# Expert stages: an early list in three parts a body, and another order of the first turns and products

### What is the reference?

```python
def _moe(x, Wg, W1, b1, W2, b2):
    S, B, _ = x.shape
    xf = x.reshape(S * B, D)                  # D = 128
    logits = xf @ Wg.T
    idx = jnp.argmax(logits, axis=-1)
    out = jnp.zeros_like(xf)
    for e in range(E):                        # E = 8
        m = (idx == e)[:, None].astype(xf.dtype)
        h = jax.nn.relu(xf @ W1[e] + b1[e])   # 128 -> 512
        out = out + m * (h @ W2[e] + b2[e])   # 512 -> 128
    return out.reshape(S, B, D)
y = _layer_norm(x + _mha(x, Wqkv, bqkv, Wo, bo), g1, be1)
z = _layer_norm(y + _moe(y, Wg, W1, b1, W2, b2), g2, be2)
x = x + _L0_ffn_ref(_layernorm(x, axis=-1), ...)   # twice, with other layers between
```

### What was edited?

Three things are changed in each of the two expert stages. The early list's parts are issued three in a body of VectorE, from the pair after the ninth on, and no longer two. The first tile's turn is issued in the last body of the attention block's TensorE program, ahead of the last rank product, with one filler product behind it where two stood. The second tile's turn is issued behind the first tile's products and no longer ahead of them, and the two filler products ahead of it are gone.

```diff
@@ attention_block, tensor
                         if i == PAIRS + 6:
-                            spin(pe, AV, 2)
+                            first_turn(pe, n)
+                            spin(pe, bank[5], 1)
@@ attention_block, vector
                     if has(13):
                         p = i - 13
-                        early_list(dve, n, 2 * (p - K_SEEN))
+                        early_list(dve, n, 3 * (p - K_SEEN))
...
-                        early_list(dve, n, 2 * (p - K_SEEN) + 1)
+                        early_list(dve, n, 3 * (p - K_SEEN) + 1)
...
+                    if has(13):
+                        early_list(dve, n, 3 * (i - 13 - K_SEEN) + 2)
                     if has(11):
@@ new function
+        def first_turn(pe, n):
+
+            if n == 0:
+                pe.wait_ge(hat_kept, N_F)
+            pe.wait_ge(loaded[0], times(0, ZS, n) + 16)
+            after(pe, e_s["zt"], 2 * n * ET)
+            nc.tensor.transpose(bank[0][:, 0:P], zs(0)[:, 0:D], ident[:, :]).then_inc(e_s["turned"], 1)
@@ experts, tensor
-                    if has(0):
-                        if isinstance(i, int) and i == 1:
-                            spin(pe, bank[5], 2)
+                    first = isinstance(i, int) and i < 2
+
+                    def turn_next():
+
                         pe.wait_ge(loaded[s % ZS], lap(0) * 16 + (times(s % ZS, ZS, n) + 16))
                         after(pe, g["zt"], 2 * (o + i))
                         nc.tensor.transpose(TB[:, 0:P], zs(s % ZS)[:, 0:D], ident[:, :]).then_inc(g["turned"], 1)
+                    if has(0) and not first:
+                        turn_next()
                     if has(1):
...
+                    if has(0) and first and i > 0:
+                        turn_next()
                     if has(2):
```

### Where does the old version spend its time?

How to read it: one execution, slowest core, us unless ns; L and a number is a source line. 1 busy time by engine, 2 the same in 40 slices (tenths; PEclk the granted TensorE clock), 3 DMA queues, 4 the chain that set the end, 5 groups by cost and what they waited for, 6 DMA issues and landing times.

```text
span 615.2 us, 18556 instructions
## 1 busy us (share of the span) xinstructions
PE 577.1 (94%) x5660; PEld 502.4 (82%) x5660; DVE 451.5 (73%) x2195; ACT 419.2 (68%) x1066; POOL 364.2 (59%) x524
## 2 busy tenths in 40 slices
PE   8999999996999979999998999999989998999993
PEld 5889999973788759999995878888768876899992
DVE  2676778965788977999973555555568887898994
ACT  3577787988889647788854355445488964777881
POOL 4456668999066674788862222232205777477886
PEclk8999999998999988999999999999999999999998
DMA  5872000113144472433214000000014445233320
GB/s 138 243 275 72 2 10 18 36 36 113 43 124 143 142 245 71 122 102 94 74 47 116 11 27 19 19 19 27 28 39 124 142 135 162 65 97 90 97 78 25
DMA packets 59486, 53.36 MB, mean 87 GB/s; under 512 B 9372, under 2 KB 53829, under 8 KB 59069
## 3 DMA queue, kind: packets, MB, share of 16 engines
q1 hardware_dynamic: 52442, 35.67, 21.1%
q0 software_dynamic: 5568, 12.96, 6.2%
q10 hardware_dynamic: 1378, 3.55, 1.5%
HBM read 30.81 MB, written 19.83 MB: 82 GB/s over the span
## 4 chain that ended last, share of the span: by engine, by line
PE 63%; DVE 11%; POOL 9%; issue 8%; ACT 3%; DMA 3%; DVEq 1%; ACTq 1%; POOLq 0%; SPq 0%
POOL x_dram L1552 5%; PE wide L1798 5%; PE bank L1782 5%; PE wide L1767 5%; PE wide L653 4%; PE bank L1604 4%; PE wide L1276 2%; PE bank L1247 2%; PE wide L697 2%; PE bank L706 2%; PE wide L1277 2%; POOL rstd L1545 2%; PE wide L1615 2%; PE wide L670 2%; PE wide L1303 2%
## 5 line engine op out<-in xcount | busy, mean ns | idle before, releaser
L1604 PE MATMUL bank<-zt,late 128*128 128x128 f32 x624 | 86.5, 281 | 2.7 <-DVE room_f L1673 2.6
L1505 POOL DMA_INDIRECT sorted_dram<-rows_e,pos x64 | 64.1, 1001 | 32.2 <-issue 31.3
L1604 PEld LDWEIGHTS bank<-zt,late 128*128 128x128 f32 x624 | 78.5, 196 | 4.5 <-DVE room_f L1673 4.1
L1748 POOL TENSOR_TENSOR rstd<-var_m,half_neg 128x4 f32<-128x4 f32 (+1 forms) x20 | 17.7, 887 | 93.7 <-DVE var_m L1892 93.7
L1545 POOL TENSOR_TENSOR rstd<-var_e,half_neg 128x1 f32<-128x1 f32 x78 | 53.9, 691 | 19.1 <-DVE var_e L1682 17.0
L1615 PE MATMUL wide<-late,room_f 128*128 128x128 f32 x416 | 55.1, 275 | 0.0
L1630 ACT ACTIVATE late<-we 128x512 f32 x80 | 50.4, 631 | 6.2 <-issue 2.3
L1615 PEld LDWEIGHTS wide<-late,room_f 128*128 128x128 f32 x416 | 50.6, 192 | 0.4 <-issue 0.4
L1552 POOL DMA_INDIRECT out<-xout,dest x39 | 40.2, 1031 | 12.4 <-issue 11.9
L1498 POOL TENSOR_TENSOR rstd<-var_m,half_neg 128x2 f32<-128x2 f32 x32 | 23.0, 719 | 39.3 <-DVE var_m L1395 38.3
L1552 POOL DMA_INDIRECT x_dram<-xout,dest x39 | 40.1, 1029 | 9.0 <-issue 9.0
(11 more groups left out here) (332 smaller groups left out, 1781.7 us busy)
## 6 DMA issues: line engine op xcount, KB each, us to landing
rows_e<-sorted_dram SPq DMA_DIRECT2D x78, 128.5 KB, 2.1
we<-L_ffn_W SPq DMA_DIRECT2D x16, 256.0 KB
early<-late SPq DMA_DIRECT2D x128, 32.0 KB
rows_e<-y_dram SPq DMA_DIRECT2D x32, 128.0 KB
sorted_dram<-L_attn_a_x ACTq DMA_DIRECT2D x2, 1028.0 KB
y_dram<-grams SPq DMA_DIRECT2D x16, 128.0 KB, 1.8
y_dram<-att_t SPq DMA_DIRECT2D x16, 128.0 KB, 1.8
xa<-x_dram SPq DMA_DIRECT2D x3, 640.0 KB, 6.4
```

What stands on the lines that cost most here:

```text
L1505: nc.gpsimd.indirect_dma_start(sorted_dram[n][:, :], bass.IndirectOffsetOnAxis(ap=pos[:, p % 3, t:t + 1], axis=0), pay[:, p % PAYS, t, :], ...
L1604: last = nc.tensor.matmul(to[:, (m % 2) * P:(m % 2 + 1) * P], we_t[:, c1, m * P:(m + 1) * P], zt[:, c1, 0, 0:P], start=True, stop=True)
```

### How fast was the old version?

| what | value |
|---|---|
| median of 3 runs (lowest to highest) | 617.38 us (616.07 to 619.98) |
| the profiled execution's own time, and its span | 616.96 us, 615.2 us |
| TensorE busy, share of the span | 577.1 us, 94% |
| VectorE, ScalarE, GpSimd busy | 451.5, 419.2, 364.2 us |
| first-layer products of both expert stages (L1604) | 624 matmuls, 86.5 us |
| second-layer products (L1615) | 416 matmuls in the largest group, 55.1 us |
| early turns (L1594) | 78, first at 229.0 us, last at 599.4 us |

### Faster or slower?

New time over old: 1.007, so slower.

The kernel after takes 623.82 us (median of 7 runs, 620.73 to 624.84), the kernel before 618.42 us beside it (7 runs, 615.55 to 620.41): ratio 1.007, 95% interval 1.0044 to 1.0096, slower by some 4.3 us (the two medians lie 5.4 us apart; the ratio and its interval decide). The profiled execution took 623.89 us, its span is 622.2 us, 7.0 us more than before.

A forecast was written before the change was run, and what follows sets the result against it. TensorE was taken to bound the stages where the change acts, waiting at their starts and then without gaps, so start gains carry to the end: 617.4 - 2 x 0.5 = 616.4 us, range 614.4 to 618.4 us.

The forecast's parts named there:

- The list would be ready about 3.5 us sooner: Early list on VectorE: finished one body sooner, so the nine loads, issued from 222.25 us, start sooner.
- The first products would start 2 us sooner: Start of first expert stage: first products right behind the totals, near 229.1 us, 2.0 us earlier.
- The second stage would have the same shape: Second expert stage, first products at 522.24 us of 1.92 us: again 0.5 us gained.
- Most of it would be given back: Behind the second turn: ScalarE's copy, relu and second copy, some 1.1 us; second tile's products at 232.8, not 233.35 us.
- This gap would leave the clock as it was: About 1.2 us gap behind the second turn: central forecast charged no later clock rise, keeping 0.5 us gained per stage.
- the strongest way to slower: Stage starts: clock may rise later, two product groups at 1.9 not 1.1 us; 2 x 1.6 us more.
- the 619.6 us: Kernel time if the slower clock held in both stages; over 1% slower was given chance 0.03.
- The list was work moved, not removed: Early list work in VectorE's attention bodies: only moved earlier, no gain of its own.

The follow-up runs named there:

- the fifth run: The whole change once more, against the kernel before: 624.35 us, ratio 1.008 (1.0048 to 1.0111).

### Why was the prediction wrong?

The prediction was 616.4 us, 1 us faster; measured were 623.82 us beside 618.42 us, ratio 1.007. (A turn is the transpose of a tile of rows, a group the four products of one layer on one tile. A body is one pass of the attention block's pipeline, with one rank product, which ranks its tokens; the expert stage starts behind the last of them. The list says which rows the first tiles hold.)

The main cause: the second tile's turn was put behind the first tile's products. TensorE then stands idle for 1.08 us until ScalarE has done its copies, and stays at half clock for two to three product groups longer (1.9 us and not 1.06 us each) in both stages. The first tile's second-layer products took 1.9 us in all six profiled stage starts with this gap and 1.06 or 1.07 us in all ten without it. Undoing it gives the time back, in three comparisons: with the second turn ahead again, all else as after, the kernel went from ratios of 1.007 and 1.008 to 1.0016; with only the gap filled, to 1.0012; and with the list in two parts, undoing the order moved it from 1.0033 to 0.9962, 0.7% or 4.4 us. The second cause is the list in three parts a body: put back to two it moved the ratio from 1.007 and 1.008 to 1.0033, and from 1.0016 to 0.9962 where the order was undone too, 2.3 to 3.3 us. With both undone the kernel is faster than before (617.07 us, 0.9962, interval 0.9938 to 0.9986).

Point by point:

- The list would be ready about 3.5 us sooner, so that the first turn need not wait for its load. Right in its effect: the loads were issued from 220.32 us and not 222.25 us, and the first turn did not wait.
- The first products would start 2 us sooner, near 229.1 us. Behind the last rank product they did in the first stage (1.72 us behind it and not 3.89 us), and by half of that in the second (1.73 and not 2.81 us). That is the gain that stays with both costs undone. In the program's own time they did not: they started at 231.25 us, before at 231.13 us, since the last rank product itself came 2.3 us later.
- The second stage would have the same shape. It did not: before, its last rank product ran at full clock (0.40 us, against 0.61 us in the first stage). Counted from the last rank product, the second tile's products came 0.8 us sooner in the first stage and 0.4 us later in the second, where 0.5 us sooner was forecast for each.
- Most of it would be given back through ScalarE's chain behind the second turn. Right: the gap was foreseen at about 1.2 us and measured 1.08 us in both stages.
- This gap would leave the clock as it was, and 0.5 us a stage would remain. This step failed. That the clock might rise later was named as the strongest way to slower, at 1.6 us a stage, but the 619.6 us that it gave were left outside the range. It happened in both stages, and from the second tile's products to the fourth tile's it cost 2.45 us (6.75 for 4.30 us) and 2.25 us (6.32 for 4.07 us), since the third tile's products were slow too (1.91 us in the first stage, 1.51 us in the second, for 1.06).
- The list was work moved, not removed, and was therefore put at nothing. This step failed too. It went from bodies in which VectorE waits for GpSimd anyway into bodies in which VectorE was full: the three bodies that take the parts earlier grew from 11.6 to 13.9 us in the first attention block and from 10.65 to 11.45 us in the second, and the bodies behind them gave back 0.3 us and nothing. Of the 2.3 us in the first block about 1.5 us is the clock: with three parts the granted clock of the second of these bodies fell to 0.70 in four of five profiled runs, with two parts in none of three; in the fifth run the clock stayed and the three bodies took 12.4 us. That the fuller body makes the clock fall is likely by these counts, but no run shows it by itself.

The trace had the means to see both: the idle time ahead of VectorE's operations in each body tells which bodies are full, and the first tile's products already stood at half clock when a gap was put behind them.

The Trainium skill, page "TensorE: Matmul & The Clock Gate", part "The HAM clock gate", section "What's actually happening", says that "the default state is throttled, and activity releases the throttle". The runs agree: filling the idle 1.08 us with products of no use brought the first tile's second-layer products from 1.91 to 1.06 us.

### What carries over to other kernels?

While TensorE is at half clock, an idle microsecond can cost more than itself (here 1.08 us idle was followed by 2.3 to 2.5 us lost in slow groups): put the work that feeds the next engine's chain (here the next turn) ahead of the long products, so that no gap opens until the clock is back, or fill the gap. Before small work is moved to start something sooner, look at each body by itself: moved from a body that waits for another engine into a full one, it costs time (here 0.8 us a block), and whatever waits behind it can lose its clock. A change of several parts is worth undoing one by one: here what was left, the early first turn and fewer fillers, gained 0.4%, the list cost 0.4% to 0.5%, and the second turn's place 0.5% to 0.7%.

### What did the hardware show that was not expected?

A wait of TensorE of 1.72 us, where it had been 1.27 us, was followed in four of five profiled runs by half clock for the greater part of the next body, a body of small products: granted clock 0.70, and 1.5 us more for the body. In the fifth run, behind the same wait of 1.72 us, the body kept 1.00; so the wait alone does not decide it, and what does stays open. Likewise the last rank product of a block ran at full clock in some profiled runs (0.40 us) and at half clock in others (0.61 us); without any change of the order that alone went with 1.5 us between this product and the fifth tile's products (10.9 and 11.0 us, 12.4 and 12.5 us). Filling a gap of 1.08 us with 1.83 us of products of no use was no loss: from the last rank product to the fifth tile's products it took 11.6 us and not 14.1 us. And a stretch that no edit touches, from the fifth tile's products to the second block's first query product, took 205.0 us in four of eight profiled runs, 206.2 to 206.8 us in three and 209.2 us in one, in which the granted clock was 0.74 over 20 us between the stages; differences of a few microseconds between single executions are no evidence without the trace.
